# Joining and routing: two chunks deep in place of three

**Profiler page.** The page is one execution under the profiler, slowest core; times in us unless marked ns, Lnnn a source line. Parts: engine busy times, 40 slices in busy tenths (PEclk is TensorE's granted clock), DMA queues, the critical chain, the costliest instruction groups (busy, mean ns, idle before and its releaser), DMA issues. The chain is left out here.

```text
span 2553.6 us, 45924 instructions
## 1 busy us (share of the span) xinstructions
PE 2252.7 (88%) x17489; PEld 1931.5 (76%) x17489; DVE 2136.3 (84%) x3711; ACT 1921.8 (75%) x3291; POOL 400.1 (16%) x448
## 2 busy tenths in 40 slices
PE   6379999999999949799999999999976389999997
PEld 5378998998999937566666666666654389999997
DVE  4889999999999967588998888888758468888885
ACT  2689999999999735377888888888867267777775
POOL 0000000000000000001000000000007545444453
PEclk9789999999999979799999999999987699999999
DMA  6013133224322055230433223335122766666663
GB/s 159 2 50 76 48 80 76 59 68 82 65 56 57 4 157 162 82 89 19 85 85 69 59 46 83 71 78 107 51 59 103 174 224 212 215 212 216 216 216 99
DMA packets 129927, 259.96 MB, mean 102 GB/s; under 512 B 27360, under 2 KB 96608, under 8 KB 120416
## 3 DMA queue, kind: packets, MB, share of 16 engines
q0 software_dynamic: 33072, 153.41, 22.0%
q1 hardware_dynamic: 96624, 103.40, 16.0%
HBM read 209.48 MB, written 76.26 MB: 112 GB/s over the span
## 5 line engine op out<-in xcount | busy, mean ns | idle before, releaser
L530 ACT ACTIVATE ga_above<-ga_s1b,s 128x512 bf16<-128x512 f32 x1024 | 635.8, 708 | 39.5 <-DVE ga_pos L601 32.9
L507 PE MATMUL ga_acc<-ge,ga_pos 128*128 128x195 bf16 x4096 | 394.1, 249 | 76.1 <-DVE ga_pos L601 72.4
L1196 DVE TENSOR_REDUCE sa_mx<-sa_ps_n 128x1 f32<-128x512 f32 (+2 forms) x576 | 369.1, 645 | 107.7 <-PE sa_ps_n L1087 60.9
L507 PEld LDWEIGHTS ga_acc<-ge,ga_pos 128*128 128x128 bf16 x4096 | 353.0, 98 | 79.5 <-DVE ga_pos L601 74.4
L1180 ACT ACTIVATE sa_ps_s<-sa_ps_s 128x512 f32<-128x512 f32 (+1 forms) x576 | 316.3, 549 | 119.5 <-PE sa_ps_s L1108 96.3
L507 PE MATMUL ga_acc<-gf,ga_neg 128*128 128x195 bf16 x4096 | 392.1, 248 | 14.7 <-DVE ga_neg L607 14.4
L1219 DVE TENSOR_TENSOR sa_pl<-sa_ps_s,sa_ph 128x512 fp32r<-128x512 f32 (+1 forms) x576 | 364.7, 636 | 10.7 <-ACT sa_ph L1188 10.0
L507 PEld LDWEIGHTS ga_acc<-gf,ga_neg 128*128 128x128 bf16 x4096 | 347.5, 98 | 28.3 <-DVE ga_neg L607 25.0
L1188 ACT ACTIVATE sa_ph<-sa_ps_s 128x512 fp32r<-128x512 f32 (+1 forms) x576 | 323.6, 562 | 16.9
L601 DVE TENSOR_TENSOR ga_pos<-ga_above,edge 128x2048 bf16<-128x2048 bf16 x216 | 262.2, 1214 | 8.1 <-ACT ga_above L530 7.4
L607 DVE TENSOR_TENSOR ga_neg<-ga_pos,edge 128x2048 bf16<-128x2048 bf16 x216 | 262.1, 1213 | 0.0
(11 more groups left out here) (336 smaller groups left out, 5145.9 us busy)
## 6 DMA issues: line engine op xcount, KB each, us to landing
sorted_rows<-sa_zeros SPq DMA_DIRECT2D x16, 2120.0 KB, 12.9
edge<-adj POOLq DMA_DIRECT2D x27, 1024.0 KB, 8.0
ga_s1b<-s_rows SPq DMA_DIRECT2D x32, 256.0 KB, 4.6
ga_edge<-adj POOLq DMA_DIRECT2D x5, 1024.0 KB, 9.5
queries_a<-q_high SPq DMA_DIRECT2D x36, 128.0 KB, 3.2
gp_space<-x SPq DMA_DIRECT2D x8, 512.0 KB, 4.7
ga_out<-x SPq DMA_DIRECT2D x8, 512.0 KB, 4.1
out<-ga_out SPq DMA_DIRECT2D x8, 512.0 KB, 2.9
```

The lines of the kernel that those rows point to most:

```text
L507: last = pe.matmul(acc[h % 2][:, it * 512 + r * GW:it * 512 + (r + 1) * GW], mask[:, n % MASKS, j, it * P:(it + 1) * P], g[:, jt * H + h, ...
L530: last = act.activation(above[quad % ABOVES][:, j, :], s1b[:, h, :], ACT.Relu, bias=keep.s[:, QUAD * n + j, 0, h:h + 1])
L1196: dve.tensor_reduce(mx[n % 2][:, it, kc:kc + 1], ps_n[f % 2][:, 0:cols], AX.X, ALU.max).then_inc(part_max[f % 2], 1)
```

**Starting point.**

- median of 3 runs: 2559.28 us (2558.43 to 2561.27)
- the profiled execution: 2555.36 us, span 2553.6 us
- TensorE busy: 2252.7 us, 88%
- VectorE busy: 2136.3 us, 84%
- ScalarE busy: 1921.8 us, 75%
- GpSimd busy: 400.1 us, 16%
- granted TensorE clock, mean: 0.948
- 1924 to 1946 us: TensorE, VectorE, ScalarE, GpSimd busy: 16.64, 19.77, 18.01, 15.53 of 22.00 us, clock 0.81
- 1968 to 1990 us: the same: 3.06, 18.75, 5.83, 16.52 of 22.00 us, clock 0.50

**Task.**

```python
x = x + y @ wo.T                                   # the join
flat = _rmsnorm(x, ln2_w).reshape(-1, Cx)
probs = jax.nn.softmax(flat @ router_w.T, axis=-1) # the scores
tp, ti = jax.lax.top_k(probs, TOPK)                # the choice, TOPK = 2 of NE = 8
tp = tp / (jnp.sum(tp, axis=-1, keepdims=True) + 1e-09)
weights = jnp.sum(tp[..., None] * jax.nn.one_hot(ti, NE, dtype=flat.dtype), axis=1)
out = jnp.zeros_like(flat)
for e in range(NE):
    hh = jax.nn.silu(flat @ w1[e].T) * (flat @ w3[e].T)
    out = out + weights[:, e:e + 1] * (hh @ w2[e].T)
return x + out.reshape(Bx, Tx, Cx)
```

**Modification.** The chunk that is chosen and weighed in iteration c is now c-1, and `put` takes c-2. On TensorE `rank` follows the turned scores of the same chunk. On VectorE `keep_scores` moves from the end of the iteration to behind `add`, `scale_scores` behind it, and `choose` and `weigh` to the end behind `low_rows`. On ScalarE `rows` moves behind `high_rows`. The extra calls behind the loops go away, but for the last `put`. The operations themselves are the same.

```diff
@@ -1462,9 +1462,8 @@
                 if c == 0:
                     pe.wait_ge(cast_in, 16)
                     pe.wait_ge(set_up, 3)
-                if c - 2 in closes:
-                    rank(closes[c - 2])
-            rank(G - 1)
+                if c - 1 in closes:
+                    rank(closes[c - 1])
             pe.wait_ge(places_done, G)
             pe.matmul(ps_r[:, 0:E], ones[:], sofar_b[G - 1][:], start=True, stop=True).then_inc(counted, 1)
 
@@ -1523,18 +1522,15 @@
                     high_part(c + 1)
                 if c - 1 in closes:
                     roots(closes[c - 1])
-                if c - 2 in closes:
-                    rows(closes[c - 2])
                 if c >= 1:
                     keep_scores(c - 1)
                 if c < NC:
                     high_rows(c)
-                if c - 2 in closes:
-                    exps(closes[c - 2])
+                if c - 1 in closes:
+                    rows(closes[c - 1])
+                    exps(closes[c - 1])
                 if c < NC:
                     squares(c)
-            rows(G - 1)
-            exps(G - 1)
             act.wait_ge(expert_in[0], 16)
             act.activation(keep.wh[0][:], keep.raw[0][:], ACT.Copy).then_inc(expert_high, 1)
 
@@ -1632,28 +1628,23 @@
 
             low_part(0)
             for c in range(NC + 1):
-                if c - 3 in closes:
-                    put(closes[c - 3])
+                if c - 2 in closes:
+                    put(closes[c - 2])
                 if c + 1 < NC:
                     low_part(c + 1)
                 if c - 1 in closes:
                     mean_squares(closes[c - 1])
-                if c - 2 in closes:
-                    scale_scores(closes[c - 2])
                 if c < NC:
                     add(c)
-                if c - 2 in closes:
-                    choose(closes[c - 2])
+                if c >= 1:
+                    keep_scores(c - 1)
+                if c - 1 in closes:
+                    scale_scores(closes[c - 1])
                 if c < NC:
                     low_rows(c)
-                if c - 2 in closes:
-                    weigh(closes[c - 2])
-                if c >= 1:
-                    keep_scores(c - 1)
-            put(closes[NC - 2])
-            scale_scores(G - 1)
-            choose(G - 1)
-            weigh(G - 1)
+                if c - 1 in closes:
+                    choose(closes[c - 1])
+                    weigh(closes[c - 1])
             put(G - 1)
 
             dve.wait_ge(counted, 1)
```

**Outcome.** The edit cost 0.82% of the run time.

The changed kernel takes 2580.19 us (median of 4 runs, 2579.12 to 2581.02) against 2558.86 us for the kernel before (4 runs beside it, 2557.35 to 2561.27). The ratio is 1.0082, with a 95% interval of 1.007 to 1.0094: 21.3 us slower.

The account below looks back on a forecast made before the run. A closed loop through TensorE and VectorE was to bound each chunk: six periods of 15.5 us from 1909 reach 2002, plus 10 and 3 us give the gather at 2015 against 1988.68, 26 us later: 2585 us, range 2573 to 2600.

Parts of the forecast that it names:

- VectorE sets the pace before, at 10.7 us a chunk, and the gather of the experts' weights moves the end one for one: First scatter to weights' gather, kernel before: VectorE almost gapless, seven chunks in 74.96 us; delaying the gather delays the end equally.
- The join is no longer hidden: TensorE's queue: rank waits for a choice ending the same iteration, exposing the join; rank to join's end 5.6 us.
- The loop is 15 us, and 15.5 with the lower clock: Rank, join, add, scores, scaling, low_rows and choice sum to 15 us a chunk against 10.7; 15.5 us taken.
- The terms: Loop: rank to join's end 5.6 us, add 1.2, scores turned 1.5, scaling 1.4, low_rows 1.4, choice 3.4, copy and handoffs 0.5.
- The allowance: Join on TensorE: idling some 7 us a chunk brings more low clock, so 15.5 us taken instead of 15.
- The first places come 4 us earlier, and the last chunk needs 13 us to the gather: First places near 1909 us; after the last but one chunk at 2002, about 10 us plus 3 for the plan.
- The scores wait 1.5 us for the turn of the rows: Between add's end and the scores turned: 1.5 us, counted as one term of the 15 us loop.
- the forecast's reason for the join to be exposed: TensorE's queue: rank waits for the choice made at the same iteration's end, and the join starts only after rank.

**Why the prediction was right.**

The main cause, outright: making the choice one chunk earlier closed a loop through TensorE and VectorE that the longer pipeline had kept open. VectorE, which had finished a chunk's places every 10.9 us while the join ran, with 0.8 us of idle time in six chunks, stood still for 25.4 us in six, and the period rose to 15.1 us. 16.2 us of the idle time follow the count of the places, which stands in TensorE's queue ahead of the next turn and join (10.2 us until the join was done, 6.0 us until the turned chunk's high part was); 9.2 us are the wait for the scores, which is a part of the loop but costs time without it too, as the point on the scores shows.

Point by point:

- *VectorE sets the pace before, at 10.7 us a chunk, and the gather of the experts' weights moves the end one for one.* The second half held: the gather moved from 1988.68 to 2012.77 us, by 24.1, and the profiled span grew by 25.4 us. The first held for the first chunks only. VectorE's places came 10.9 us apart there, but from 1958 us on the scatters themselves, 10.2 us for eight, set the pace on GpSimd, and the plan for the gather was ready at 1985.6 us, 3.1 us before GpSimd came to it. The 10.7 us are the mean of both. This lag hid some 3 us of VectorE's delay in the changed kernel.
- *The join is no longer hidden.* It held. The count of the places waits for the choice, and the turn behind it began 0.03 us after the count's last product had begun (1921.98 and 1921.95 us), behind 6.52 us of idle time. The turn needs nothing from the count; it stands behind it in the queue. The Trainium skill's page "PSUM — Partial Sum Buffer", section "Engine vs sequencer instructions", says that matmuls start and complete in program order; this trace agrees, as the turn starts behind the count after those 6.52 us. With the count moved behind the join (and the places stored behind the low rows), both waits that follow the count were gone and the kernel took 2570.3 us.
- *The loop is 15 us, and 15.5 with the lower clock.* The terms held: two periods in the trace took 14.6 and 15.7 us, by how many of the join's 24 products ran at the low clock, 0.21 us apart in place of 0.12. The granted clock was 0.69 to 0.77 from 1902 to 1968 us, where it had been 0.78 to 0.81. The allowance was too large: the mean is 15.1 us, 2.3 us less over six chunks, half of the distance between the 2585 us forecast and the 2580 us measured. The other half is in no step of the loop: the traced execution of the kernel before took 2555.36 us, 3.5 us less than the median, that of the changed kernel 0.6 us more than its own, so a shift read from the traces is some 3 us above the shift of the medians (24.1 us of the gather, 21.3 us).
- *The first places come 4 us earlier, and the last chunk needs 13 us to the gather.* They came at 1909.06 us (1913.25 before), and from the last but one chunk's places to the gather it was 13.0 us: 9.3 to the last places and 3.7 for the plan, where the forecast had 10 and 3.
- *The scores wait 1.5 us for the turn of the rows.* Right in size, but the prediction counted it only as one more term of the loop. It is a cost of its own: with only the copy of the scores moved behind the residual's add, in the kernel before, which keeps its depth of three, the kernel took 2570.2 us against 2557.4 for the kernel before beside it, 12.8 us more at a period of 12.5 us. So the forecast's reason for the join to be exposed covers some 10 us of the loss (2580.2 to 2570.3 when the count is moved away), and this wait can account for the rest.
- *What was not the cause.* The shorter depth in itself costs little. With the count behind the join, and the storing of the places laid into the wait for the scores, the choice is still two chunks deep and the kernel takes 2561.7 us, ratio 1.0013 (1.0002 to 1.0023) to the kernel before. The storing laid there alone, with the count left ahead of the join, gave 2580.2 us: as long as the loop was closed, filling idle time with work that is not on it brought nothing.

How the two costs divide in the changed kernel is not exact: each run that removes one changes the other (with the count behind the join the wait for the scores went from 1.53 to about 2.6 us a chunk).

**What to carry to other kernels.**

Before a stage of a pipeline is taken out, go round the loop that this leaves, through every engine's queue and not only along the data: an instruction that waits for late data holds back what stands behind it in its queue, needed or not, as the count held the next turn and join here. If the sum of that loop is above the busy time of the engine that sets the pace (here 15.1 us against 10.9), the shorter pipeline loses the difference in each iteration, although it starts earlier. If the depth is to be shorter, move the late wait behind the work that does not need it first, and only then use the idle times that are left.

**What had not been expected of the hardware.**

A wait in one place can grow through TensorE's clock when another is removed. With the count behind the join, TensorE idled 3.07 us ahead of the count and 1.13 us ahead of the turn of the rows, and the eight transposes of that turn then took 1.97 us in place of 1.10. The clock had fallen behind the count: the score's products started 0.23 us apart up to 1947.44 us, and 0.42 us apart from 1947.79 us on. From 1946 to 1968 us the granted clock was 0.69 there, against 0.81 in the kernel before; it was 0.69 in the changed kernel too, but there the slow stretch fell on the next chunk's turn and join. VectorE's wait for the scores grew by 1.1 us a chunk, and the run took 4 us more than expected.

Which idle time brings the low clock to the turn of the rows is not shown. With the places stored behind the add as well, turns behind 1.9 us of idle time took 1.09 us in one chunk and 1.92 us in another, and the chunks took 11.6 and 12.75 us accordingly.

The Trainium skill's page "TensorE: Matmul & The Clock Gate", section "What's actually happening", has two clock states and none between; the transposes' two durations and the products' two spacings here agree with that.
